# Attention: weighted sums halved on GpSimd, high half of transposed x read from PSUM, GpSimd's low halves of x ahead of its normalisation

### Which function is being tuned?

```python
def _swa(x_in, wq, wk, wv, wo):
    B, S, D = x_in.shape
    h, dh = (NUM_HEADS, D // NUM_HEADS)          # 4 heads of 64
    q = (x_in @ wq.T).reshape(B, S, h, dh).transpose(0, 2, 1, 3)
    k = (x_in @ wk.T).reshape(B, S, h, dh).transpose(0, 2, 1, 3)
    v = (x_in @ wv.T).reshape(B, S, h, dh).transpose(0, 2, 1, 3)
    i = jnp.arange(S)[:, None]
    j = jnp.arange(S)[None, :]
    mask = (j <= i) & (j > i - WINDOW)           # WINDOW = 128
    logits = jnp.einsum('bhqd,bhkd->bhqk', q, k) / np.sqrt(dh).astype(np.float32)
    logits = jnp.where(mask, logits, NEG)
    attn = jax.nn.softmax(logits, axis=-1)
    out = jnp.einsum('bhqk,bhkd->bhqd', attn, v)
    out = out.transpose(0, 2, 1, 3).reshape(B, S, D)
    return out @ wo.T

# the rest of the layer, with out_swa = _swa(layernorm(x) behind 64 memory rows)
grads = jax.grad(loss_fn)((w1, b1, w2, b2))      # an MLP fitted to out_swa, one step
out_mem = _mlp(*upd, k_flat).reshape(x_in.shape)
out_merged = g1 * out_swa + g2 * out_mem
# the second layer: a mixture of 8 experts, two for each token
```

### What was edited?

The weighted sums of a block, in PSUM, were rounded to a high half by ScalarE, and VectorE subtracted that from PSUM for the low half. Now ScalarE copies them in full to a new tile in SBUF, and GpSimd makes both halves from it, behind its normalisation of the turn. TensorE's next weighted sums wait for ScalarE's copy alone. The high half of transposed x is made by VectorE from the PSUM bank, not from ScalarE's copy of it in SBUF, so the bank comes free behind that. In each turn GpSimd makes the low halves of x before the normalisation, not after it.

```diff
--- before.py
+++ after.py
@@ -257,6 +257,7 @@
         ptl = [sb(f"probT_l{i}", [P, 2, HEADS, P], F32R) for i in range(2)]
         ah = [sb(f"attnT_h{i}", [P, KC, GRP * P], F32R) for i in range(2)]
         al = [sb(f"attnT_l{i}", [P, KC, GRP * P], F32R) for i in range(2)]
+        a_full = sb("attnT_full", [P, KC, P])
         oT = shared.oT[:].rearrange("p (k t) -> p k t", k=KC)
 
         ps_s = ps("ps_scores", [P, 2, 2, 2 * P])
@@ -293,16 +294,17 @@
         w_high, w_low = signal("w_high", range(4)), signal("w_low", range(4))
         xT_high = signal("xT_high", kinds["x"])
         qk_low, v_low = signal("qk_low", kinds["qk"]), signal("v_low", kinds["v"])
-        top_made, bias_made, recip_made, pt_low, av_low = (
-            signal(n, turns) for n in ("top_made", "bias_made", "recip_made", "pt_low", "av_low"))
+        top_made, bias_made, recip_made, pt_low = (
+            signal(n, turns) for n in ("top_made", "bias_made", "recip_made", "pt_low"))
 
         xT_full = signal("xT_full", kinds["x"])
         qk_high, v_high = signal("qk_high", kinds["qk"]), signal("v_high", kinds["v"])
-        exp_made, pt_high, av_high = (signal(n, turns) for n in ("exp_made", "pt_high", "av_high"))
+        exp_made, pt_high, av_full = (signal(n, turns) for n in ("exp_made", "pt_high", "av_full"))
         out_full, w1_high, w2T_high = signal("out_full", kinds["o"]), signal("w1_high", range(4)), signal("w2T_high", range(2))
 
         half_set, rstd_made = signal("half_set", [0]), signal("rstd_made", groups)
         xT_low, prob_made = signal("xT_low", kinds["x"]), signal("prob_made", turns)
+        av_high, av_low = signal("av_high", turns), signal("av_low", turns)
 
 
         w1_turns, w2T_turns = (NBLK - 11, NBLK - 10, NBLK - 7, NBLK - 6), (NBLK, NBLK + 1)
@@ -335,7 +337,7 @@
             if n < 0:
                 return half_set.sem, 0
             kind, *key = use[n]
-            return {"x": xT_full, "qk": qk_low, "v": v_low, "o": out_full}[kind].at(*key)
+            return {"x": xT_high, "qk": qk_low, "v": v_low, "o": out_full}[kind].at(*key)
 
         def final_use(G):
 
@@ -418,7 +420,7 @@
                 G = group(g)
                 pe.wait_ge(*v_low.at(0 if G == MEM else G, 1))
                 pe.wait_ge(*pt_low.at(g))
-                pe.wait_ge(*av_low.at(g - 1))
+                pe.wait_ge(*av_full.at(g - 1))
                 for c2 in range(KC):
                     vc = slice(c2 * P, (c2 + 1) * P)
                     i = matmul_split(e, ps_av[:, c2], [(vh[par][:, at + kb, vc], vl[par][:, at + kb, vc]) for kb in range(2)],
@@ -495,14 +497,13 @@
                                      scale=1.0 / DH ** 0.5, accum_out=sm[:, 2, h:h + 1])
                 i.then_inc(*exp_made(g))
 
-            def round_av(g):
-                G, cols = group(g), rows_in_group(g)
+            def copy_av(g):
                 act.wait_ge(*av_done.at(g))
-                act.wait_ge(*out_done.at(before(G), KC - 1))
+                act.wait_ge(*av_low.at(g - 1))
                 for half in range(2):
                     r = slice(half * DH, (half + 1) * DH)
-                    i = e.activation(ah[slot(G)][r, :, cols], ps_av[r, :, half * P:(half + 1) * P], ACTF.Copy)
-                i.then_inc(*av_high(g))
+                    i = e.activation(a_full[r], ps_av[r, :, half * P:(half + 1) * P], ACTF.Copy)
+                i.then_inc(*av_full(g))
 
             def round_w1(n):
                 k, cols = n // 2, slice((n % 2) * (HID // 2), (n % 2 + 1) * (HID // 2))
@@ -528,7 +529,7 @@
                 if a in turns:
                     soft(a)
                 if a - 3 in turns:
-                    round_av(a - 3)
+                    copy_av(a - 3)
                 for kind, *key in late + output_at(a):
                     do[kind](*key)
                 if a in w1_turns:
@@ -578,7 +579,8 @@
                 cols = slice(2 * h * P, (2 * h + min(2, blocks(G))) * P)
                 dve.wait_ge(*xT_full.at(G, h))
                 dve.wait_ge(*final_use(before(G)))
-                e.tensor_copy(xTh[s][:, :, cols], xT[s][:, :, cols]).then_inc(*xT_high(G, h))
+                ps_x = bank("x", G, h)[:].rearrange("p (k t) -> p k t", k=KC)
+                e.tensor_copy(xTh[s][:, :, cols], ps_x[:, :, 0:min(2, blocks(G)) * P]).then_inc(*xT_high(G, h))
 
             def rest_qk(G, t):
                 n = blocks(G) * P
@@ -616,15 +618,6 @@
             def rest_pt(g):
                 dve.wait_ge(*pt_high.at(g))
                 e.tensor_tensor(ptl[g % 2][:], ps_pt[:], pth[g % 2][:], ALU.subtract).then_inc(*pt_low(g))
-
-            def rest_av(g):
-                G, cols = group(g), rows_in_group(g)
-                dve.wait_ge(*av_high.at(g))
-                for half in range(2):
-                    r = slice(half * DH, (half + 1) * DH)
-                    i = e.tensor_tensor(al[slot(G)][r, :, cols], ps_av[r, :, half * P:(half + 1) * P],
-                                        ah[slot(G)][r, :, cols], ALU.subtract)
-                i.then_inc(*av_low(g))
 
             def rest_w2T(k):
                 dve.wait_ge(*w2T_high.at(k))
@@ -656,8 +649,6 @@
                     do[kind](*key)
                 if a - 2 in turns:
                     rest_pt(a - 2)
-                if a - 3 in turns:
-                    rest_av(a - 3)
                 for kind, *key in late:
                     do[kind](*key)
                 if 0 <= a and G < NGRP and j == 0:
@@ -688,6 +679,15 @@
                 p, sm = pr[g % NPR], small[g % NPR]
                 pool.wait_ge(*recip_made.at(g))
                 e.tensor_tensor(p[:], p[:], sm[:, 3].unsqueeze(2).broadcast_to([P, HEADS, 2 * P]), ALU.mult).then_inc(*prob_made(g))
+
+            def halve_av(g):
+                G, cols = group(g), rows_in_group(g)
+                pool.wait_ge(*av_full.at(g))
+                pool.wait_ge(*out_done.at(before(G), KC - 1))
+                e.tensor_copy(ah[slot(G)][:, :, cols], a_full[:]).then_inc(*av_high(g))
+                pool.wait_ge(*av_high.at(g))
+                e.tensor_tensor(al[slot(G)][:, :, cols], a_full[:], ah[slot(G)][:, :, cols],
+                                ALU.subtract).then_inc(*av_low(g))
 
             def rest_w1(n):
                 k, cols = n // 2, slice((n % 2) * (HID // 2), (n % 2 + 1) * (HID // 2))
@@ -705,13 +705,15 @@
                     rest_x(*u[1:])
             for a in TURNS:
                 early, late = steps_at(a)
-                if a - 1 in turns:
-                    normalise(a - 1)
                 for kind, *key in early + late:
                     if kind == "x":
                         rest_x(*key)
+                if a - 1 in turns:
+                    normalise(a - 1)
                 if 0 <= a and a % GRP == 0 and a // GRP + 3 < NGRP:
                     root(a // GRP + 3)
+                if a - 3 in turns:
+                    halve_av(a - 3)
                 if a - 1 in w1_turns:
                     rest_w1(w1_turns.index(a - 1))
```

### Where does the old version spend its time?

The page is one execution under the profiler, slowest core; times in us unless marked ns, Lnnn a source line. Parts: engine busy times, 40 slices in busy tenths (PEclk is TensorE's granted clock), DMA queues, the critical chain, the costliest instruction groups (busy, mean ns, idle before and its releaser), DMA issues. The chain is left out here.

```text
span 2562.1 us, 41058 instructions
## 1 busy us (share of the span) xinstructions
PE 2427.1 (95%) x15649; PEld 2156.8 (84%) x15649; DVE 1833.0 (72%) x3835; ACT 1288.7 (50%) x2259; POOL 1343.6 (52%) x810
## 2 busy tenths in 40 slices
PE   6999999799999999999999979999999969999998
PEld 5877887589888889998888867777777759999998
DVE  6888887576777777777676666666666666777766
ACT  3777777644444444444444435565565523444333
POOL 2344344456666666666666633666666643343333
PEclk9999999999999999999999989999999979999999
DMA  3222221340101000000000032322222134444441
GB/s 121 65 87 75 67 81 61 123 170 26 34 26 30 25 26 25 25 26 27 32 30 21 18 120 69 97 95 84 86 82 74 37 123 132 133 137 136 151 141 56
DMA packets 135284, 190.33 MB, mean 74 GB/s; under 512 B 13426, under 2 KB 103959, under 8 KB 134960
## 3 DMA queue, kind: packets, MB, share of 16 engines
q1 hardware_dynamic: 121264, 157.27, 18.9%
q0 software_dynamic: 13824, 30.44, 3.6%
HBM read 123.13 MB, written 72.12 MB: 76 GB/s over the span
## 5 line engine op out<-in xcount | busy, mean ns | idle before, releaser
L690 POOL TENSOR_TENSOR prob<-prob,softmax_small 128x1024 f32<-128x1024 f32 x65 | 124.6, 1917 | 243.4 <-DVE softmax_small L614 243.4
L2112 POOL TENSOR_TENSOR m_hl<-m_hf,m_hh 128x512 fp32r<-128x512 f32 x112 | 168.9, 1521 | 145.7 <-ACT m_hh L1775 145.5
L2473 POOL DMA_INDIRECT out<-e_ys,slot_token x80 | 83.1, 1039 | 231.4 <-DVE e_ys L2429 222.2
L104 PE MATMUL e_ps_y<-r_w_h,e_hl 128*128 128x256 f32 x640 | 181.1, 283 | 0.0
L104 PE MATMUL e_ps_y<-r_w_l,e_hh 128*128 128x256 f32 x640 | 179.0, 280 | 0.0
L104 PE MATMUL e_ps_y<-r_w_h,e_hh 128*128 128x256 f32 x640 | 178.9, 280 | 0.0
L822 POOL DMA_INDIRECT xbuf_d<-xn,scatter_rows x128 | 151.5, 1183 | 47.4 <-issue 38.1
L2362 ACT ACTIVATE e_hf<-e_ps_z,e_b 128x640 f32<-128x640 f32 x128 | 102.0, 797 | 147.1 <-PE e_ps_z L104 140.3
L104 PE MATMUL e_ps_z<-slotsT_h,w_l 128*128 128x320 f32 x512 | 159.1, 311 | 1.3 <-DVE slotsT_l L2407 1.3
L104 PE MATMUL e_ps_z<-slotsT_l,w_h 128*128 128x320 f32 x512 | 159.0, 310 | 0.0
L104 PE MATMUL e_ps_z<-slotsT_h,w_h 128*128 128x320 f32 x512 | 158.8, 310 | 0.0
(11 more groups left out here) (305 smaller groups left out, 9016.1 us busy)
## 6 DMA issues: line engine op xcount, KB each, us to landing
shared_x<-in_x SPq DMA_DIRECT2D x32, 512.0 KB, 5.1
shared_xT<-xT_d SPq DMA_DIRECT2D x64, 256.0 KB, 4.8
new_w1T<-in_W SPq DMA_DIRECT2D x16, 1024.0 KB
new_w2T<-in_W SPq DMA_DIRECT2D x16, 1024.0 KB
xbuf_d<-new_w1T SPq DMA_DIRECT2D x16, 650.0 KB, 8.0
slots<-xbuf_d SPq DMA_DIRECT2D x15, 650.0 KB
xn_d<-xn SPq DMA_DIRECT2D x32, 256.0 KB, 2.5
xT_d<-shared_xT SPq DMA_DIRECT2D x32, 256.0 KB, 2.5
```

Source lines behind the costliest of these rows:

```text
L104: i = e.matmul(out, a, b, start=first and not onto and n == 0, stop=last and n == len(terms) - 1, skip_group_check=onto)
L690: e.tensor_tensor(p[:], p[:], sm[:, 3].unsqueeze(2).broadcast_to([P, HEADS, 2 * P]), ALU.mult).then_inc(*prob_made(g))
L2112: e.tensor_tensor(hl[:, t, 0:N], hf[(HC * C + t) % NZ][:, 0:N], hh[:, t, 0:N], ALU.subtract).then_inc(*h_low(C, t))
L2473: e.indirect_dma_start(io["out"], bass.IndirectOffsetOnAxis(ap=token[i % 2][:, b:b + 1], axis=0), ys[:, b], None, bounds_check=NT - 1, oob ...
```

### How long did it take before?

| | |
|---|---|
| time, median of 3 runs | 2567.61 us (2565.03 to 2570.35) |
| span of the profiled execution | 2562.1 us |
| TensorE busy in the span | 2427.1 us (95%) |
| VectorE busy | 1833.0 us (72%) |
| GpSimd busy | 1343.6 us (52%) |
| ScalarE busy | 1288.7 us (50%) |

### What was predicted before the run?

TensorE was taken to set the attention phase's pace, so only its waits could be won. Terms of 18 + 8 + 2 - 5 gave 23 us faster: 2545 us predicted, range 2528 to 2561 us.

### Did it help?

The edit saved 1.5% of the run time.

| kernel | median, us | runs | ratio to before (95%) |
|---|---|---|---|
| before | 2568.98 | 4 | |
| with the change | 2528.43 | 4 | 0.9846 (0.9832 to 0.9860) |

The change makes the kernel 40.5 us faster. That is inside the range, 0.4 us from its lower end, and 17.5 us more than the sum of 23 us.

What follows compares the result with a forecast made beforehand.

Steps and rivals of the forecast that it cites:

- the sum of 23 us: Attention phase: TensorE's waits won, 18 + 8 + 2 us, less 5 us for later probabilities, make 23 us faster.
- The wait for the low halves of x: First projection of each group waits for GpSimd, 22.6 us in 15 waits; 18 us counted as won.
- The wait of the transposes of x for v: Transposes of x wait 10.6 us for VectorE's rest of v; 8 us counted as won.
- The wait of the weighted sums: Weighted sums' own wait, 3.1 us, would end at ScalarE's copy; 2 us counted as won.
- the three terms: TensorE's waits for low halves of x, for v and of the weighted sums: 18, 8 and 2 us won.
- the charge of 5 us: Normalised probabilities come later in the turn that brings x: transposes lose perhaps 0.3 us, 5 us over 16 groups.
- The feared 2 us for a rounding copy: GpSimd's rounding copy of the weighted sums, for which no row gave a time, might cost some 2 us.
- the case for a slower kernel: GpSimd's rounding copy or traffic delays normalisation; transposes wait 0.5 us in most turns, near 2578 us; chance of slower 0.06.
- a gain of the bank read: VectorE's high halves of x, read from PSUM, save about 1.1 us a group on VectorE.

### Why was the prediction right in direction and short in size?

**Main cause.** The kernel got 40.5 us faster (ratio 0.9846) because two limits of the attention phase were lifted together: a loop that ran through VectorE and ScalarE in each turn, and GpSimd's order, by which TensorE waited once a group for the low halves of x. With the weighted sums alone on GpSimd the kernel gained 20.7 us; with the two changes on x alone 3.7 us; with the sums and the new order on GpSimd, but not the bank read, 37.2 us; with the sums and the bank read, but not the order, 23.2 us. So the order is worth about 16 us once the sums are off VectorE, while order and bank read together bring 3.7 us as long as the sums are on it.

The profiled executions show where the gain arose. The middle part goes from the first weighted sums to the last projection of v, the last turns from there to the last weighted sums:

| kernel | middle part, us | last turns, us |
|---|---|---|
| before | 369.1 | 55.2 |
| x alone (bank read and order) | 367.8 | 56.0 |
| sums alone | 357.4 | 46.7 |
| sums and bank read | 351.9 | 46.8 |
| sums and order | 341.1 | 46.8 |
| full change | 341.7 | 46.8 |
| full change, VectorE still waiting for ScalarE's copy of the sums | 349.1 | 49.3 |

**The loop, which the prediction had not seen.** It said that TensorE set the pace and that only its waits could be won. The traces show a second limit. A turn of before, from the timeline (start, us, engine, operation), goes from VectorE's first row maximum to the next turn's:

```profile
202.72 0.42 DVE L604 CUSTOM_DVE_ANT_0 prob<-ps_scores,a_masks 128x256 f32<-128x256 f32 x1
...
204.41 0.51 ACT L494 ACTIVATE prob<-prob,softmax_small 128x256 f32<-128x256 f32 x1 [0.51 <-DVE softmax_small L609]
...
206.40 0.75 ACT L504 ACTIVATE attnT_h<-ps_av 64x256 fp32r<-64x256 f32 x2
...
207.19 0.86 DVE L625 TENSOR_TENSOR attnT_l<-ps_av,attnT_h 64x256 fp32r<-64x256 f32 x2 [1.02 <-ACT attnT_h L504]
...
208.08 0.69 DVE L594 TENSOR_TENSOR vl<-ps_proj,vh 128x512 fp32r<-128x512 f32 x1
...
208.69 0.73 DVE L566 TENSOR_SCALAR xn<-shared_x,ln_mv,ln_rstd 128x256 f32<-128x256 f32 x2
...
209.33 0.42 DVE L604 CUSTOM_DVE_ANT_0 prob<-ps_scores,a_masks 128x256 f32<-128x256 f32 x1
```

The exponentials wait for the maxima, ScalarE's high halves of the sums come behind the exponentials, VectorE waits for them (1.02 us), makes the low halves (0.86 us), then those of v and the normalised x, and only then the next maxima. No step of this chain has slack, and this turn takes 6.61 us. TensorE's small waits fell out of the loop: where one of them is removed and the loop stays, TensorE arrives earlier at the next. That is why the kernel with the changes on x alone lost its wait for x (22.6 to 6.0 us) and gained only 3.7 us. Its wait for v rose from 10.6 to 17.6 us, and its other waits by some 2 us. The rest stands in no wait: from 64 to 400 us TensorE is idle for 18.8 us in place of 24.8 us, but busy for 317.2 us in place of 311.2 us with eight more matmuls, each kind as long as before, so that they overlap less.

After the change TensorE sets the pace: from 64 to 400 us it is idle for 1.8 us. VectorE still waits for ScalarE there, 70.9 us for the high halves of v and k against 39.2 us for those of the sums before, and this costs nothing.

The last turns show the loop bare, with no projections to q, k and v between. Before:

```profile
462.58 0.42 DVE L604 CUSTOM_DVE_ANT_0 prob<-ps_scores,a_masks 128x256 f32<-128x256 f32 x1
...
464.29 0.51 ACT L494 ACTIVATE prob<-prob,softmax_small 128x256 f32<-128x256 f32 x1 [1.03 <-DVE softmax_small L609]
...
466.27 0.75 ACT L504 ACTIVATE attnT_h<-ps_av 64x256 fp32r<-64x256 f32 x2
...
467.06 0.86 DVE L625 TENSOR_TENSOR attnT_l<-ps_av,attnT_h 64x256 fp32r<-64x256 f32 x2 [1.61 <-ACT attnT_h L504]
467.95 0.42 DVE L604 CUSTOM_DVE_ANT_0 prob<-ps_scores,a_masks 128x256 f32<-128x256 f32 x1
```

And after:

```profile
428.49 0.42 DVE L606 CUSTOM_DVE_ANT_0 prob<-ps_scores,a_masks 128x256 f32<-128x256 f32 x1 [1.39 <-PE ps_scores L405]
...
430.56 1.23 DVE L620 TENSOR_TENSOR probT_l<-ps_probT,probT_h 128x1024 fp32r<-128x1024 f32 x1 [0.32 <-ACT probT_h L490]
431.82 0.42 DVE L606 CUSTOM_DVE_ANT_0 prob<-ps_scores,a_masks 128x256 f32<-128x256 f32 x1
```

Before, the next maxima start 5.37 us behind the last, right behind the low halves of the sums (467.06 + 0.86 us). So it goes for six turns, from 441.13 to 473.31 us, 5.36 or 5.37 us each. After, VectorE goes from the probabilities' low halves straight to the maxima, 3.33 us behind the last, and ahead of the turn shown it waited 1.39 us for TensorE. The turns differ now: the five from 413.55 to 435.79 us take 3.33 to 5.48 us, 4.4 us on average. The last turns together gave 8.4 us (55.2 to 46.8 us), and the kernel with the sums alone has all of it (46.7 us).

**The wait of VectorE counted by itself.** With the full change, but VectorE still waiting at the old place for ScalarE's copy, with nothing to do there, the kernel took 2540.62 us, some 12 us more than without that wait; with VectorE's work on the sums there as well, and their bank freed by it (the changes on x alone), it took 2563.98 us. The step of 23.4 us between the two holds the work of VectorE and the earlier release of the bank together.

**The terms of the sum.** The wait for the low halves of x was counted at 18 us, and fell by 17.0 us. The wait of the transposes of x for v was counted at 8 us, and fell by 9.5 us. The wait of the weighted sums, 3.1 us up to 480 us and 5.8 us up to the end of the phase, was counted at 2 us and is gone. As changes of waits the first two sizes were good. But the prediction took each for a gain of its own. For the changes on x its count gives up to 18 us, and alone they brought 3.7 us; for the sums it gives 10 us, and alone they brought 20.7 us. That its terms come near the idle time which the whole change took away is in part luck: the limits were lifted together.

Up to the end of the last turns (492 us before, 455 us after) TensorE's idle time fell by 31.6 us, where the three terms make 28 us, and its busy time by 5.4 us. With the charge of 5 us that did not come, these account for 14.0 of the 17.5 us by which the gain exceeds the sum. The other 3.5 us can't be told from the spread of single executions.

**The charge of 5 us did not come.** The prediction feared that the transposes would wait longer for probabilities normalised later. That wait fell from 4.3 to 3.0 us. GpSimd's rounding of the sums took 397 ns and its subtraction 739 ns, 1.14 us a turn where 1.4 us were estimated, and the whole of it fits into GpSimd's idle time: it is busy for 204 of 336 us. The feared 2 us for a rounding copy, on which the case for a slower kernel rested, was five times too much.

**The clock gave some more.** TensorE's busy time over the whole kernel fell from 2427.1 to 2418.6 us with the same 15649 matmuls, 5.4 us of it up to the end of the last turns and 3.1 us in code that is the same in both. Part of that is a dip of the last turns of before (columns: stretch, length, busy us and instructions of PE, PEld, DVE, ACT and POOL, granted clock, DMA share, GB/s):

```profile
466.00:472.00 6.00, 5.12 (x33) 4.53 (x33) 3.67 (x13) 4.38 (x14) 2.21 (x2) 0.72 0.82 277
```

Its 256-column matmuls took 0.41 to 0.42 us from 468 to 471 us, at the level of 1.2 GHz, behind waits of 1.22 and 0.51 us, and 0.28 us in the turns ahead of it. After, the granted clock is 1.00 from 403 to 455 us. The dip cost about 1.7 us, an estimate from the 0.28 of the clock that was missing over 6 us. Another 1.7 us of the busy time lies in the opening, where the granted clock from 50 to 60 us was 0.75 before and 0.93 after. This need not be the change's doing: in the six kernels that were run with a part of the change or a variant of it, the clock was 0.67 to 0.80 there, also in the one with sums and order (0.68), whose time can't be told from that of the full change. The remaining 2 us lie in the middle part, where the clock is 1.00 in both.

**The bank read was credited with what the order did.** The prediction took 1258 ns for a rounding pass of VectorE over x in SBUF, 692 ns for one from PSUM, and counted the difference as a gain of the bank read. VectorE's passes over x (min/median/max ns) before, with sums and new order but x read from SBUF, and after:

```profile
L581 DVE CAST w_h<-shared_xT x33: 286/427/2122, 14.0 to 411.0; 128x512 fp32r<-128x512 f32 x32, 128x256 fp32r<-128x256 f32 x1
```

```profile
L582 DVE CAST w_h<-shared_xT x33: 285/420/1219, 14.3 to 385.7; 128x512 fp32r<-128x512 f32 x32, 128x256 fp32r<-128x256 f32 x1
```

```profile
L583 DVE CAST w_h<-ps_proj x33: 417/679/692, 14.0 to 382.3; 128x512 fp32r<-128x512 f32 x32, 128x256 fp32r<-128x256 f32 x1
```

The mean of 1258 ns hid two kinds: about 0.43 us, and up to 2.1 us for a pass that ran beside GpSimd's normalisation (1.99 us). With GpSimd's low halves first, GpSimd stands still in the turns of the groups while VectorE rounds x, and the mean of a pass from SBUF is 453 ns (the longest, 1219 ns, ran in the opening beside a GpSimd pass of 1.28 us), less than the 673 ns from the bank. The kernel without the bank read took 2530.19 us against 2528.43 us with it, intervals overlapping; with the bank read but the old order it took 2544.23 us. Under the old order the bank read did help a little: with the sums alone the gain was 20.7 us, with sums and bank read 23.2 us.

**What stays open.** The run with the low halves of the sums made a turn later, on VectorE, was 51.2 us slower, since the weighted sums then waited 55.5 us for their bank. It shows that a late release of that bank costs much. How much of the 20.7 us of the sums comes from the bank being freed by ScalarE's copy, and not from VectorE's relief, wasn't measured apart. In the middle part of before, from 64 to 433 us, the trace has no wait of TensorE for this bank; its 5.8 us, in eight waits, lie in the last turns. That speaks for VectorE's relief in the middle part, without proving it.

The profiled span of the full change is 42.2 us shorter than that of before. Of this, 2.7 us lie in the opening: the first weighted sums start at 63.6 us before, at 60.9 us with the full change, and at 64.7 to 67.2 us in the six kernels with a part or a variant of it. Another 4.1 us lie behind the attention phase, where the code is the same: from the gradient phase's first product of x to the end it takes 2064.9 us before, 2060.8 us with the full change, and between 2060.2 and 2065.0 us in those six, with the shortest in the kernel with the changes on x alone. Neither part is shown to come from the change, and of the 3.7 us that the changes on x alone brought, the middle part and the last turns of its trace show 0.5 us.

### What carries over to other kernels?

Before waits are added up as gains, follow one turn around its loop: from an operation to the same operation of the next turn, through every engine. If no step of it has slack, a wait taken away elsewhere comes back at the next wait, and taking work out of the loop can be worth more than the waits that are seen to end on it. When two changes each lift one of two near-equal limits, the pair can be worth more than the sum of the parts (here 40.5 us against 20.7 and 3.7 us), so a part that brings nothing alone should be tried again beside the other.

### What did the runs show of the hardware?

A rounding pass of VectorE over 128x512 float32 in SBUF took 0.42 us alone and up to 2.12 us beside a GpSimd operation on SBUF of 1.9 us; the same pass from PSUM took at most 0.69 us, also with GpSimd's normalisation running beside it (in the kernel with sums and bank read, two passes took 1.26 us from 185.53 us, and GpSimd's operation started at 185.69 us). The Trainium skill, page "SBUF — State Buffer", section "Who interferes with whom", says that VectorE and GpSimd share one pair of SBUF ports, that a single-source VectorE copy or cast between SBUF operands can claim it, and that one of the two then blocks for the whole instruction of the other. The trace agrees: the slow passes have about the length of GpSimd's normalisation, and neither the passes from PSUM nor those made while GpSimd stood still have it.

A plain rounding copy of 128x256 on GpSimd took 397 ns, half of the 739 ns that its subtraction on as many elements took.
